# Edge passes of a graph network: eight groups of register loads at once, additions placed one by one

**Trace summary.** The page is one execution under the profiler, slowest core; times in us unless marked ns, Lnnn a source line. Parts: engine busy times, 40 slices in busy tenths (PEclk is TensorE's granted clock), DMA queues, the critical chain, the costliest instruction groups (busy, mean ns, idle before and its releaser), DMA issues.

```text
span 3469.3 us, 43671 instructions
## 1 busy us (share of the span) xinstructions
PE 1980.4 (57%) x12013; PEld 1518.3 (44%) x12014; DVE 1970.3 (57%) x5117; ACT 1345.8 (39%) x3302; POOL 2276.4 (66%) x2359
## 2 busy tenths in 40 slices
PE   0027777774858567555655555456555555555553
PEld 0014444442434366555655554345455455545421
DVE  7848888883142455444444444466666566666523
ACT  3246666660031255333544332434434434334200
POOL 0777777776777677777777774477777777775000
PEclk9995555555978555555555555676767667677776
DMA  1000000001700222222222220333323223332092
GB/s 36 1 1 2 1 2 2 2 2 42 202 4 7 73 61 59 52 52 54 54 53 53 53 53 18 98 81 79 79 80 80 74 75 81 79 79 58 8 185 44
DMA packets 182553, 183.69 MB, mean 53 GB/s; under 512 B 78913, under 2 KB 155693, under 8 KB 181809
## 3 DMA queue, kind: packets, MB, share of 16 engines
q1 hardware_dynamic: 106885, 101.96, 12.8%
q0 software_dynamic: 75424, 78.83, 9.5%
HBM read 153.57 MB, written 27.03 MB: 52 GB/s over the span
## 4 chain that ended last, share of the span: by engine, by line
POOL 41%; issue 25%; DVE 18%; PE 6%; DVEq 3%; SPq 3%; DMA 2%; ACT 1%; ACTq 0%; PEldq 0%; POOLq 0%
POOL sorted_edges L260 22%; POOL gx L1470 19%; DVE part_prod L1560 6%; DVE acc L1542 6%; PE psum L1615 3%; SPq L2076 2%; DVE prod L1571 2%; DVEq L1534 1%; DVEq L1542 1%; DMA adj_again<-adj_saved 1%; DVE oh_t L1528 1%; DVE runs L393 1%; DVEq L1535 1%; ACT sq_s L1505 1%; PE psum L1931 1%
## 5 line engine op out<-in xcount | busy, mean ns | idle before, releaser
L1470 POOL DMA_INDIRECT gx<-gather_table,gidx_s x1568 | 1495.6, 954 | 552.5 <-issue 476.3
L260 POOL DMA_INDIRECT sorted_edges<-rec,row_i x784 | 778.9, 993 | 353.5 <-issue 260.0
L1505 ACT ACTIVATE sq_s<-cst,lo_s 128x125 f32<-128x125 f32 x1664 | 527.3, 388 | 1105.5 <-PE psum L1615 1095.8
L1615 PE MATMUL psum<-prod,oh_s 128*125 x3328 | 689.6, 376 | 388.4 <-issue 246.1
L1615 PEld LDWEIGHTS psum<-prod,oh_s 128*125 128x125 f32 x3328 | 632.4, 285 | 421.3 <-issue 420.3
L1589 PE MATMUL psum<-rel_parts,oh_t 128*128 128x96 bf16 (+1 forms) x4704 | 543.8, 292 | 463.4 <-DVE part_prod L1560 255.9
L1542 DVE TENSOR_TENSOR acc<-acc,psum 125x64 f32 (+1 forms) x1664 | 419.7, 252 | 556.1 <-issue 291.7
L1589 PEld LDWEIGHTS psum<-rel_parts,oh_t 128*128 128x128 bf16 x4704 | 471.9, 134 | 508.6 <-issue 269.4
L1560 DVE TENSOR_TENSOR part_prod<-gx,psum 128x256 f32<-128x256 f32 (+1 forms) x784 | 399.3, 551 | 347.3 <-DMA gx<-gather_table,gidx_s 201.9
L651 PE MATMUL psum<-oh_dst,oh_src 128*125 128x500 bf16 x784 | 436.0, 630 | 126.1 <-DVE oh_dst L607 107.6
L618 DVE TENSOR_TENSOR adj<-adj,psum 125x500 f32 x392 | 260.4, 664 | 76.9 <-issue 75.6
(11 more groups left out here) (362 smaller groups left out, 1063.9 us busy)
## 6 DMA issues: line engine op xcount, KB each, us to landing
tb<-sorted_types SPq DMA_DIRECT2D x392, 128.0 KB, 3.1
gx<-gather_table,gidx_s POOLq DMA_INDIRECT x1568, 2.5
adj_saved<-adj SPq DMA_DIRECT2D x1, 17171.9 KB
adj_again<-adj_saved SPq DMA_DIRECT2D x6, 2734.4 KB
sorted_edges<-rec,row_i POOLq DMA_INDIRECT x784
gather_table<-scaled SPq DMA_DIRECT2D x12, 224.0 KB
adj_saved<-adj SPq DMA_DIRECT2D x1, 1993.2 KB
adj_again<-adj_saved SPq DMA_DIRECT2D x6, 317.4 KB
```

What stands on the lines that cost most here:

```text
L260: nc.gpsimd.indirect_dma_start(rec_d[c // HC], bass.IndirectOffsetOnAxis(ap=row_i[:, c:c + 1], axis=0), rec[:, c, :], None).then_inc(sent. ...
L1470: nc.gpsimd.indirect_dma_start(gx[g % DEEP][:, k, :], None, table_d[d], bass.IndirectOffsetOnAxis(ap=gidx_s[:, t:t + 1], axis=0),).then_in ...
L1505: sq = nc.scalar.activation(sq_s[:, k, :], iota[:, 0:LO], ACT.Square, bias=lo_s[:, t:t + 1], scale=-1.0)
L1615: mm = nc.tensor.matmul(ps_out[j % (BEHIND + 1)][:, k * d:(k + 1) * d], oh_s[j % OH_S][:, k, :], prod[:, bass.ds(tiles[j % MANY * GROUP + ...
```

**Timings so far.**

- time, median of 3 runs: 3473.16 us (3469.44 to 3474.52)
- the profiled execution: its own time, its span: 3471.18 us, 3469.3 us
- GpSimd busy: 2276.4 us, 66%
- VectorE busy: 1970.3 us, 57%
- TensorE busy (matmul): 1980.4 us, 57%
- chain that ended last: GpSimd 41%, issue 25%, VectorE 18%, TensorE 6%
- L1542, additions into the accumulator: 1664, 252 ns each, idle before them 556.1 us, of it issue 291.7 us
- L1560, products: 784, 551 ns each, idle before them 347.3 us, of it for gathered rows 201.9 us

**Computes.**

```python
def direction(idx, etype, W):
    row, col = (idx[0], idx[1])
    norm = compute_norm(row, col, n)
    m = ccorr(x[col], rel_full[etype]) @ W
    m = m * norm[:, None]
    return jax.ops.segment_sum(m, row, num_segments=n)
```

**Modification.** In both passes 32 registers are loaded at a time instead of 16, once in eight groups, and the same registers serve both passes. VectorE's load stands behind the two products and the one-hot of its group, ahead of the addition of the halves. The four additions of a group are placed one behind the first product, one behind the second, one behind the one-hot and one behind the addition of the halves; in a group with a load, one stands behind the load and three behind the addition of the halves. Each addition has its own semaphore increment, and waits for the one before it.

```diff
@@ -1443,8 +1443,9 @@
         group_done, squared, sums_added = signal("group_done"), signal("squared"), signal("sums_added")
         AHEAD = 3
         BEHIND = 3
-        MANY = 4
+        MANY = 8
         OH_S = 8
+        bucket_regs, tile_regs = [], []
 
         def spans_with(g):
 
@@ -1528,24 +1529,29 @@
                             v.tensor_scalar(oh_t[g % (AHEAD + 1)][:], tb[g % RING][:], part, None,
                                             ALU.is_equal).then_inc(oh_t_made.sem, 1)
 
-                        regs = [dve.alloc_register(f"bucket{d}_{k}") for k in range(MANY * GROUP)]
+                        regs = bucket_regs or [dve.alloc_register(f"bucket_{k}") for k in range(MANY * GROUP)]
+                        bucket_regs[:] = regs
 
                         def load_buckets(first):
                             dve.load(regs, bucket_r[0:1, first:first + MANY * GROUP])
                             return [dve.snap(r, min_val=0, max_val=BUCKETS - 1) for r in regs]
 
-                        def add_group(g, buckets):
-
-                            dve.wait_ge(group_done.sem, g + 1 + group_done.base)
-                            for k in range(GROUP):
-                                to = acc2[:, bass.ds(buckets[g % MANY * GROUP + k] * d, d)]
-                                link(v.tensor_tensor(to, to, ps_out[g % (BEHIND + 1)][:, k * d:(k + 1) * d], ALU.add))
-                            dve.sem_inc(sums_added.sem, 1)
+                        def add_span(n, buckets):
+
+                            j, k = n // GROUP, n % GROUP
+                            if k == 0:
+                                dve.wait_ge(group_done.sem, j + 1 + group_done.base)
+                            if n >= 1:
+                                dve.wait_ge(sums_added.sem, n + sums_added.base)
+                            to = acc2[:, bass.ds(buckets[n % (MANY * GROUP)] * d, d)]
+                            v.tensor_tensor(to, to, ps_out[j % (BEHIND + 1)][:, k * d:(k + 1) * d], ALU.add).then_inc(sums_added.sem, 1)
 
                         link(v.memset(acc, 0.0))
                         for g in range(AHEAD):
                             type_one_hot(g)
                         for g in range(GROUPS + BEHIND):
+                            behind = spans_with(g - BEHIND) if g >= BEHIND else range(0)
+                            adds = list(range(behind.start * GROUP, behind.stop * GROUP))
                             if g < GROUPS:
 
                                 if g < early:
@@ -1556,25 +1562,39 @@
                                 if g >= 1:
                                     dve.wait_ge(prod_done.sem, g + prod_done.base)
                                 rel = ps_rel[g % RELS_KEPT].rearrange("p (g w) -> p g w", w=RS)
-                                for s in range(2):
-                                    mul = v.tensor_tensor(
+
+                                def multiply(s):
+                                    return v.tensor_tensor(
                                         part_prod[:, :, s, :].rearrange("p g (a f) -> p g a f", a=2),
                                         gx[g % DEEP][:, :, s * d // 2:(s + 1) * d // 2].rearrange("p g (a f) -> p g a f", a=1).to_broadcast([P, GROUP, 2, d // 2]),
                                         rel[:, :, s * d // 2:s * d // 2 + d].rearrange("p g (a f) -> p g a f", a=2),
                                         ALU.mult)
-                                mul.then_inc(mult_done.sem, 1)
+                                fresh = any(j % MANY == 0 for j in behind)
+                                between = [] if fresh else adds[:3]
+                                multiply(0)
+                                for n in between[:1]:
+                                    add_span(n, buckets)
+                                multiply(1).then_inc(mult_done.sem, 1)
+                                for n in between[1:2]:
+                                    add_span(n, buckets)
                                 if g + AHEAD < GROUPS:
                                     type_one_hot(g + AHEAD)
-
+                                if fresh:
+                                    buckets = load_buckets(behind.start * GROUP)
+                                for n in between[2:] or adds[:1]:
+                                    add_span(n, buckets)
                                 dve.wait_ge(mult_done.sem, g + 1 + mult_done.base)
                                 at = g * GROUP % KEPT
                                 v.tensor_tensor(by_tile[:, at:at + GROUP, :], part_prod[:, :, 0, :], part_prod[:, :, 1, :],
                                                 ALU.add).then_inc(prod_done.sem, 1)
-                            if g >= BEHIND:
-                                for j in spans_with(g - BEHIND):
-                                    if j % MANY == 0:
-                                        buckets = load_buckets(j * GROUP)
-                                    add_group(j, buckets)
+                                for n in adds[max(1, len(between)):]:
+                                    add_span(n, buckets)
+                            else:
+                                for n in adds:
+                                    if n % (MANY * GROUP) == 0:
+                                        buckets = load_buckets(n)
+                                    add_span(n, buckets)
+                        dve.wait_ge(sums_added.sem, SPANS + sums_added.base)
                         link.close()
 
                     @block.tensor
@@ -1594,10 +1614,10 @@
                         for g in range(early):
                             mm = relations(g)
                         mm.then_inc(rel_done.sem, 1)
-                        regs = [[pe.alloc_register(f"tile{d}_{u}_{k}") for k in range(MANY * GROUP)] for u in range(2)]
+                        of = tile_regs or [pe.alloc_register(f"tile_{k}") for k in range(MANY * GROUP)]
+                        tile_regs[:] = of
 
                         def load_tiles(g):
-                            of = regs[g // MANY % 2]
                             pe.load(of, tile_r[0:1, g * GROUP:(g + MANY) * GROUP])
                             return [pe.snap(r, min_val=0, max_val=KEPT - 1) for r in of]
 
@@ -1610,15 +1630,16 @@
                                     tiles = load_tiles(j)
                                 pe.wait_ge(oh_s_made.sem, j + 1 + oh_s_made.base)
                                 if j > BEHIND:
-                                    pe.wait_ge(sums_added.sem, j - BEHIND + sums_added.base)
+                                    pe.wait_ge(sums_added.sem, GROUP * (j - BEHIND) + sums_added.base)
                                 for k in range(GROUP):
                                     mm = nc.tensor.matmul(ps_out[j % (BEHIND + 1)][:, k * d:(k + 1) * d], oh_s[j % OH_S][:, k, :],
                                                           prod[:, bass.ds(tiles[j % MANY * GROUP + k] * d, d)], start=True, stop=True)
                                 mm.then_inc(group_done.sem, 1)
             for s in (mult_done, oh_t_made, prod_done):
                 s.base += GROUPS
-            for s in (oh_s_made, squared, group_done, sums_added):
+            for s in (oh_s_made, squared, group_done):
                 s.base += SPAN_GROUPS
+            sums_added.base += SPANS
             rel_done.base += 1
             for u in range(DEEP):
                 gathered[u].base += 16 * GROUP * len(range(u, GROUPS, DEEP))
```

**Predicted.** GpSimd's gathers were taken to set the pace, with second-pass VectorE as slow and ending 78 us behind; ending 32 us behind saves 46 us, the first pass 0 to 3: 3473 - 45 = 3428 us, range 3414 to 3448.

**Effect.** The kernel needs nearly the same time, 0.25% less.

| | before | after |
|---|---|---|
| time, median of 21 runs each on the same chip | 3472.55 us | 3463.74 us |
| ratio after / before | | 0.9975 (95% interval 0.9969 to 0.9982) |
| span of the profiled execution | 3469.3 us | 3466.8 us |
| gathers of the second pass: first and last start | 2198.4, 3183.6 us | 2200.5, 3227.1 us |
| the same, from first to last | 985.2 us | 1026.6 us |

What follows compares the result with a forecast made beforehand.

Steps and rivals of the forecast that it cites:

- GpSimd sets the pace, 5.01 us a group; VectorE is as slow in the second pass and starts late: Both passes: gathers at 0.947 + 0.305 us set 5.01 us per four; second-pass VectorE also needs 5.01 and ends 78 us later.
- Eight groups take VectorE about 37 us, 4.65 a group, instead of 40: Second pass: VectorE by itself becomes faster than GpSimd's 5.01 us a group, freeing about 70 us over 196 groups.
- VectorE catches up, and the pass ends about 32 us behind the last gather instead of 78: End of the second pass: the freed time exceeds VectorE's lag, so the pass ends 46 us earlier.
- Loads of 32 and of 16 nearly cancel: VectorE's loads in eight groups: about 5 us instead of 6.8, nearly offset by waiting 5 or 6 us for TensorE, not 2.6.
- The price of 0.17 us a register: VectorE's load: 5.40 us idle for 28 registers against 3.38 for sixteen; 32 would idle 6.1 us in the old place.
- TensorE's longer load makes VectorE wait 5 or 6 us in eight groups: Second pass: TensorE's load of 32 raises VectorE's wait for it to 5 or 6 us instead of 2.6.
- two groups of slack: Between TensorE and VectorE: only two groups of slack, so loads of 32 might stall them one after the other.
- The placed additions save 0.7 us a group: VectorE's additions: placed singly they lose their chain of semaphores, an estimated gain of about 0.7 us a group.
- The first pass gains 0 to 3 us in its tail: First pass: it already waits for its gathers, so only its tail can gain, 0 to 3 us.
- If a load of 32 costs 9 us, eight groups take 42 us and the pass ends 20 us later: Second pass, strongest opposing case: loads stall TensorE and VectorE in turn, giving 3493 us; any slower result had chance 0.05.

**Why the prediction was wrong.**

The main cause of the small gain: VectorE's new rhythm slowed the gathers that pace the pass. Its additions of the halves (`prod<-part_prod`, both operands in SBUF) now often start just ahead of a gather, and a gather hit so takes 1.42 us instead of 0.95. The gathers of the second pass took 1026.6 us instead of 985.2, and these 41 us ate most of the 50 us by which VectorE came closer to the last gather. With one operand of that addition taken from PSUM (which leaves the second product out of the result) the changed kernel took 3433.2 us instead of 3463.7 and no gather took over 1.07 us; the later wait of TensorE that this needs changed nothing by itself (3463.5 us).

- *GpSimd sets the pace, 5.01 us a group; VectorE is as slow in the second pass and starts late.* The first half held. The step that failed was to take 5.01 us as a constant. It was 4 x (0.947 + 0.305) us only as long as VectorE's additions fell into the middle of gathers; in the kernel after the second pass's gathers took 1026.6/196 = 5.24 us a group. Nothing in the sum let the faster engine change the pacing one.
- *Eight groups take VectorE about 37 us, 4.65 a group, instead of 40.* They took 39.1 us in the changed kernel, and 38.8 us (4.85 a group) where the collisions were taken away. The forecast's own terms do not add up to 37 either: 40.1 less 8 x 0.7 for the additions, less 1.8 for VectorE's load, plus about 2.9 for TensorE's, is about 35.6. So the terms promised even more than the 37 shows.
- *VectorE catches up, and the pass ends about 32 us behind the last gather instead of 78.* It ended 31 us behind, where it was 80.5 before (78 came from a row cut off at the edge of its window). That the size came out is luck: the slower gathers helped. With collisions taken away and loads of 32 kept, VectorE ended 52 us behind. At 4.85 us a group it gains 0.15 us on the gathers, some 30 us in 196 groups and not 70. The forecast also left out a setback in the middle of the pass, where twelve groups have twice the spans: in the kernel before, VectorE's addition of the halves started 32 us behind the last gather of its group at group 100 and 56 us behind at group 108. The changed kernel had nearly caught up by then (5 us behind at group 96), was thrown back to 33, and caught up a second time.
- *Loads of 32 and of 16 nearly cancel.* Wrong. Loads of 32 alone, in the kernel before, made it 104 us slower (3575.3 us), about a fifth of it by a new meeting of VectorE and GpSimd and most of the rest by the loads. In the changed kernel a load of 32 idled VectorE 6.7 us where 5 were forecast. In the changed kernel loads of 16 are 20 us faster (3443.6 against 3463.7 us), there because fewer gathers are hit; without collisions they are 25 us faster (3408.4 against 3433.2 us), by VectorE's pace. The price of 0.17 us a register came from setting another stage's loads of 28 registers against these of 16, though how much other work covers each was not known. At the same place 16 registers idle VectorE 3.38 us and 32 registers 7.17, 0.24 us for each more: the price is close to proportional, and fewer, larger loads save next to nothing. The Trainium skill has the same proportion for another load: "Runtime: NRT & Kernel Launch", section "Instruction fetch mechanics", puts `TENSOR_LOAD` from HBM at about 200 ns a register even in bulk. The trace agrees in kind, with 0.24 us.
- *TensorE's longer load makes VectorE wait 5 or 6 us in eight groups.* It waited 7.1 + 0.7 us. With two groups of slack, and those now passed through in 2.98 us each, most of TensorE's load shows.
- *The placed additions save 0.7 us a group.* They save more: a group without a load or a wait takes 2.98 us instead of 3.88 (3192.16 to 3196.04 us in the timeline before), 0.9 us. They alone, with loads of 16, gave 3443.6 us, 0.9932 (0.9909 to 0.9954) of before. This is where the whole gain comes from.
- *The first pass gains 0 to 3 us in its tail.* It gained nothing: its last additions ended at 2160.2 us before and 2161.8 us after. It had more to give than its tail: without collisions its gathers took 979 us, where they took 986 us before and 988 after.
- *If a load of 32 costs 9 us, eight groups take 42 us and the pass ends 20 us later.* This was the forecast's case against itself, and it was priced too low: 1.9 us more in each of 24.5 stretches of eight groups is 47 us.

The sum as it came out, in the profiled executions: the second pass, from first gather to last addition, took 1065.7 us before and 1057.3 after. The gathers cost 41.4 us more, and VectorE's distance behind them fell by 49.8, which leaves 8.4 us, as the medians do with 8.8. (The spans of the two profiled executions differ by only 2.5 us, because the time outside this pass was longer in the second; executions of one kernel scatter by some 10 us.)

What is shown is that the collisions need both operands in SBUF, and that a gather is hit only when it starts during the addition. The later it starts in it, the less it loses: 0.47 us when it starts 0.07 us behind the addition, 0.28 us at 0.27 us (with loads of 32 in the kernel before). That a gather, which takes its row numbers from SBUF, then waits for a read interface that both engines share is an explanation that fits, and the Trainium skill has it as a rule ("SBUF — State Buffer", section "Who interferes with whom": "A DVE instruction with two SBUF inputs contends with a GpSimd instruction that reads SBUF"). The trace agrees for a gather that starts during the addition, 1.42 us instead of 0.95. It does not for an addition that starts 0.3 to 0.7 us into a gather: before the change that happened 151 times, no such gather took over 0.96 us, and the additions kept their 0.68 us. Applied ahead of the result, the rule would have named the risk; how many of the 784 gathers are hit depends on the phase of two periodic engines, which no row of the kernel before gives. Why they lock was read from timelines and not tried by a run that shifts the phase alone: the one-hot ahead of the addition stretches from 0.35 to 0.45 us while a gather runs, and then the addition starts just before the next gather.

**What to carry to other kernels.**

When an engine other than the changed one sets the pace, its pace has to be checked for being touched: list the changed engine's instructions that read two operands from SBUF, and look where in the pacing engine's cycle they start. Two loops whose periods fit into each other can lock into the worst phase. Here an operand from PSUM took the collisions away though the additions still started just ahead of gathers, in kernels that left the second product out; a complete kernel that does so was not built. Batching register loads is no gain by itself where a load's price is proportional to its registers, as here; it turned two short stalls into one long one, with no more slack to hide it.

**What the runs showed of the hardware.**

- A gather that starts 0.07 us behind the start of a 0.68 us VectorE addition with both operands in SBUF takes 1.42 us instead of 0.95, one that starts 0.27 us behind it 1.22 us; with the addition starting 0.3 to 0.7 us into the gather neither is slower (151 times before the change). With one operand in PSUM 113 gathers of the second pass started during an addition, and none of them took over 0.95 us.
- Loads of 16 and 32 registers idle VectorE 3.38 and 7.17 us at the same place, and 4.33 and 7.93 us in the tail of the pass: 0.22 to 0.24 us for each further register.
- VectorE and GpSimd settled into common cycles in stretches where neither waited for the other: 2.97 us (two gathers, one hit) in the changed kernel, 4.02 us (three gathers, one hit) with the loads alone.
